# Attention probabilities turned by products with a diagonal of inverse sums, and outputs copied out

## What was changed

VectorE inverts each head's sums and multiplies the identity by them, which gives a diagonal matrix of 125 x 125 for each head (`scale`). TensorE turns each block by an ordinary product with that diagonal instead of a transposition, so the turned block comes out divided. The product that turned the inverses into rows, ScalarE's copy of them and their buffers go; VectorE copies the outputs where it multiplied them, and waits for the read-out itself. The turn waits for the diagonal of its head where it waited for the exponentials.

```diff
                     def turn(g):
                         qi = step(g)[0]
                         for hh in range(2):
-                            pe.wait_ge(exp_done, 2 * g + hh + 1)
+                            pe.wait_ge(scale_ready, 2 * g + hh + 1)
                             for t in range(qi + 1):
-                                ins = nc.tensor.transpose(S[0:P, at(g, hh) + t // 4, ...],
-                                                          prob[:, g % 2, hh, t * P:t * P + P], ident[0:P, 0:P])
+                                ins = nc.tensor.matmul(S[0:P, at(g, hh) + t // 4, ...],
+                                                       prob[:, g % 2, hh, t * P:t * P + P], scale[:, g % 2, hh, :],
+                                                       start=True, stop=True)
                             ins.then_inc(p_turned, 1)
                     def read_out(g):
...
-                        pe.wait_ge(cols_ready, g + 1)
-                        nc.tensor.matmul(O[:, (2 + g % 2) * P:(3 + g % 2) * P],
-                                         inv_cols[:, g % 2, :, :].rearrange("p h d -> p (h d)"), ident[0:P, 0:P],
-                                         start=True, stop=True)
...
                     def exps(g, hh):
...
-                            act.wait_ge(inv_ready, g - 1)
+                            act.wait_ge(inv_ready, 2 * (g - 2) + hh + 1)
...
-                    def inverse_row(g):
-                        act.wait_ge(o_done, g + 1)
-                        if g >= 2:
-                            act.wait_ge(o_taken, g - 1)
-                        nc.scalar.copy(inv_row[:, g % 2, :], O[:, (2 + g % 2) * P:(3 + g % 2) * P]
-                                       ).then_inc(row_ready, 1)
...
                     def invert(g):
-                        dve.wait_ge(exp_done, 2 * g + 2)
-                        nc.vector.reciprocal(tinv[:, g % 2, :], total[:, g % 2, :]).then_inc(inv_ready, 1)
-                        dve.wait_ge(inv_ready, g + 1)
-                        if g >= 2:
-                            dve.wait_ge(o_done, g - 1)
-                        nc.vector.tensor_copy(inv_cols[:, g % 2, :, :],
-                                              tinv[:, g % 2, :].unsqueeze(2).to_broadcast([P, 2, HD])
-                                              ).then_inc(cols_ready, 1)
+                        for hh in range(2):
+                            dve.wait_ge(exp_done, 2 * g + hh + 1)
+                            nc.vector.reciprocal(tinv[:, g % 2, hh:hh + 1], total[:, g % 2, hh:hh + 1]
+                                                 ).then_inc(inv_ready, 1)
+                            dve.wait_ge(inv_ready, 2 * g + hh + 1)
+                            if g >= 2:
+                                dve.wait_ge(p_turned, 2 * (g - 2) + hh + 1)
+                            nc.vector.tensor_scalar(scale[:, g % 2, hh, :], ident[0:P, 0:P], tinv[:, g % 2, hh:hh + 1],
+                                                    None, ALU.mult).then_inc(scale_ready, 1)

                     def take(g):
                         i, qi = g // STEPS, step(g)[0]
-                        dve.wait_ge(row_ready, g + 1)
-                        nc.vector.tensor_tensor(oT[:, i, qi * P:qi * P + P], O[:, (g % 2) * P:(g % 2) * P + P],
-                                                inv_row[:, g % 2, :], ALU.mult).then_inc(o_taken, 1)
+                        dve.wait_ge(o_done, g + 1)
+                        nc.vector.tensor_copy(oT[:, i, qi * P:qi * P + P], O[:, (g % 2) * P:(g % 2) * P + P]
+                                              ).then_inc(o_taken, 1)
```

More of the change, by code:

```diff
@@ L1170, in build @@
             tinv = sb("tinv", [P, 2, 2], F32, ctx)
-            inv_cols = sb("inv_cols", [P, 2, 2, HD], F32, ctx)
-            inv_row = sb("inv_row", [128, 2, P], F32, ctx)
+            scale = sb("scale", [P, 2, 2, P], F32, ctx)
             zero = sb("zero", [120, D], F32, ctx)
@@ L1191, in build @@
             w_in, w_high, w_low = ([sem(f"wp_{n}{k}") for k in range(3)] for n in ("in", "hi", "lo"))
-            (made, made_act, made_dve, s_done, high_ready, exp_done, inv_ready, cols_ready, row_ready, p_turned, pt_act, pt_dve,
+            (made, made_act, made_dve, s_done, high_ready, exp_done, inv_ready, scale_ready, p_turned, pt_act, pt_dve,
              o_done, o_taken, zero_ready, zeroed) = (
                 sem(n) for n in ("grains_made", "made_act", "made_dve", "s_done", "high_ready", "exps_in", "inv_ready",
-                                 "cols_ready", "row_ready", "p_turned", "pt_act", "pt_dve", "o_done", "o_taken", "zero_ready",
+                                 "scale_ready", "p_turned", "pt_act", "pt_dve", "o_done", "o_taken", "zero_ready",
                                  "zeroed"))
@@ L1332, in turn @@
                         for hh in range(2):
-                            pe.wait_ge(exp_done, 2 * g + hh + 1)
+                            pe.wait_ge(scale_ready, 2 * g + hh + 1)
                             for t in range(qi + 1):
-                                ins = nc.tensor.transpose(S[0:P, at(g, hh) + t // 4, (t % 4) * P:(t % 4) * P + P],
-                                                          prob[:, g % 2, hh, t * P:t * P + P], ident[0:P, 0:P])
+                                ins = nc.tensor.matmul(S[0:P, at(g, hh) + t // 4, (t % 4) * P:(t % 4) * P + P],
+                                                       prob[:, g % 2, hh, t * P:t * P + P], scale[:, g % 2, hh, :],
+                                                       start=True, stop=True)
                             ins.then_inc(p_turned, 1)
@@ L1450, in _ @@
                             evacuate(g // STEPS + 1, g % STEPS)
-                        if g >= 1:
-                            inverse_row(g - 1)
                         turned_first(g)
@@ L1455, in _ @@
                             split(g // STEPS + 2, SPLITS[g % STEPS])
-                    inverse_row(ALL - 1)
                 @block.vector
```

## The program it belongs to

```python
qkv = x @ qkv_w + qkv_b
q, k, v = split into 12 heads of 64
scores = einsum('bhqd,bhkd->bhqk', q, k) / sqrt(64)
scores = where(causal, scores, -1e30)
attn = softmax(scores, axis=-1)
y = einsum('bhqk,bhkd->bhqd', attn, v)
return y @ proj_w + proj_b
```

## The kernel as it stood

| | us |
|---|---|
| median of the runs | 4150.36 |
| profiled execution, its own time | 4149.73 |
| its span | 4148.2 |
| TensorE (PE) busy, whole span | 3314.4 |
| VectorE (DVE) busy, whole span | 2140.9 |
| ScalarE (ACT) busy, whole span | 1474.7 |
| first to last turn of the attention stage | 2010.4 to 2484.6 |

### One profiled run, no edit

One profiled execution on the slowest core, in us unless ns is written; L12 is line 12 of the kernel. 1 busy time (PEld: TensorE's weight loads), 2 busy tenths in 40 slices (PEclk: granted clock), 3 DMA queues, 4 the chain that ended last, 5 costly groups with the idle time before them and its releaser, 6 DMA issues. The chain is left out here.

```text
span 4148.2 us, 62009 instructions
## 1 busy us (share of the span) xinstructions
PE 3314.4 (80%) x22393; PEld 2877.5 (69%) x22393; DVE 2140.9 (52%) x3153; ACT 1474.7 (36%) x3333; POOL 843.5 (20%) x837
## 2 busy tenths in 40 slices
PE   2949987957679959901999985549999999999992
PEld 2948874527668835500878763439999999999992
DVE  4435547885355558877344441424544444535543
ACT  2014436862044438932344430113223223232220
POOL 1024445731044437711000000120000000000002
PEclk9979998978889979955999997669999999999996
DMA  2147766842267758802102102063434334433323
GB/s 105 57 146 225 229 211 215 305 140 90 76 211 224 224 167 297 300 33 90 46 16 69 37 1 108 1 198 122 135 117 145 130 107 152 138 123 130 122 96 123
DMA packets 226755, 566.65 MB, mean 137 GB/s; under 512 B 25053, under 2 KB 125601, under 8 KB 226464
## 3 DMA queue, kind: packets, MB, share of 16 engines
q0 software_dynamic: 68800, 312.74, 23.4%
q1 hardware_dynamic: 156153, 245.40, 17.9%
q10 hardware_dynamic: 1511, 4.50, 0.3%
HBM read 507.22 MB, written 55.30 MB: 136 GB/s over the span
## 5 line engine op out<-in xcount | busy, mean ns | idle before, releaser
L773 POOL DMA_INDIRECT gs<-hs_dram,src_item x682 | 666.5, 977 | 571.6 <-PE gnn_ L1023 238.1
L1062 PE MATMUL gnn_<-gs,oh 128*125 128x388 f32 x1400 | 465.6, 495 | 8.9 <-ACT gs L1104 6.4
L838 DVE TENSOR_TENSOR gs<-gs,gnn_ 128x776 f32<-128x776 f32 x314 | 302.2, 963 | 257.1 <-PE gnn_ L991 257.0
L1081 ACT ACTIVATE rz<-gnn_ 128x384 f32<-128x384 f32 x664 | 290.6, 489 | 381.7 <-PE gnn_ L1004 380.5
L1103 ACT ACTIVATE gs<-gs,exT 128x96 f32<-128x96 f32 x1400 | 402.2, 362 | 48.8 <-DMA gs<-hs_dram,src_item 43.9
L1875 PE MATMUL ring_<-xT_high,wf_high 128*128 128x390 f32 x1152 | 397.1, 345 | 14.2 <-DVE xT_low L2008 11.2
L1062 PEld LDWEIGHTS gnn_<-gs,oh 128*125 128x125 f32 x1400 | 252.8, 189 | 221.2 <-DVE oh L919 63.7
L1875 PE MATMUL accu_<-hid_high,wj_high 128*128 128x390 f32 x1152 | 400.0, 347 | 0.0
L1875 PE MATMUL ring_<-xT_high,wf_low 128*128 128x390 f32 x1152 | 394.9, 343 | 0.0
L1875 PE MATMUL ring_<-xT_low,wf_high 128*128 128x390 f32 x1152 | 394.4, 342 | 0.0
L1875 PE MATMUL accu_<-hid_high,wj_low 128*128 128x390 f32 x1152 | 393.3, 341 | 0.0
(11 more groups left out here) (346 smaller groups left out, 6024.4 us busy)
## 6 DMA issues: line engine op xcount, KB each, us to landing
wf<-in_L_ffn_exp_fc_w_dram SPq DMA_DIRECT2D x96, 768.0 KB, 6.0
wj<-in_L_ffn_exp_proj_w_dram SPq DMA_DIRECT2D x96, 768.0 KB, 4.4
gs<-hs_dram,src_item POOLq DMA_INDIRECT x682, 4.6
drow<-drel_dram SPq DMA_DIRECT2D x78, 125.0 KB
slot_in<-zero SPq DMA_DIRECT2D x1, 9360.0 KB, 51.8
xs<-slot_in POOLq DMA_DIRECT2D x8, 1152.0 KB
slot_out<-ys POOLq DMA_DIRECT2D x8, 1152.0 KB, 5.1
hs_dram<-x SPq DMA_DIRECT2D x20, 378.9 KB
```

Of the source, the lines that this page charges most:

```text
L773: nc.gpsimd.indirect_dma_start(out=gs[:, s, :], out_offset=None, in_=table, in_offset=bass.IndirectOffsetOnAxis(ap=at, axis=0)).then_inc(g ...
L838: nc.vector.tensor_tensor(to, to, ex_p[place_of[i] % 2][:, :, 0:W2], ALU.add).then_inc(z_ready, 1)
L1062: ins = nc.tensor.matmul(sums[r % SUMS][0:P, k, 0:W2], oh[:, o + u, :], gs[:, s + u, k * W2:k * W2 + W2], start=(u == 0), stop=(u == n - 1))
L1081: nc.scalar.activation(rz[:, i % 8, 384 * half:384 * half + 384], zt[n % 3][:, 0:384], ACT.Relu).then_inc(relu_done, 1)
```

## On the chip

Run time went up by 1.6%.

| | before | after |
|---|---|---|
| median, us (lowest to highest; 4 runs each) | 4149.19 (4140.79 to 4151.13) | 4210.93 (4207.47 to 4215.42) |
| span of the profiled execution | 4148.2 | 4213.9 |
| TensorE busy, whole span | 3314.4 | 3367.8 |
| ratio after to before, 95% interval | | 1.0157 (1.0141 to 1.0173) |

A forecast was written before the change was run, and what follows sets the result against it. The prediction took TensorE to bound the attention stage over five of six pairs. Second passes 73, less 4 hidden, less 14 for removed products, plus 7 for the diagonal's wait, less 3, gave 4150 + 59 = 4209 us, range 4185 to 4236.

The forecast's parts named there:

- sum of 59 us: Whole kernel: 73 - 4 - 14 + 7 - 3 = 59 us, added to 4150 for 4209 us.
- TensorE bounds the stage in five of six pairs: Attention stage: TensorE busy 77.05 of 80 us at full clock; in the last pair, without grains, 59.58 of 80.
- Two passes for a product, one for a transposition: Turn on TensorE: 660 second passes of 0.11 us, about 73 us added, nearly all on TensorE's path.
- 4 of them hidden in the last pair: Turn in the last pair: its sixth of the second passes, 12 us, may hide in part, say 4 us.
- 60 products of 0.32 us, counted as 14 us: Removed products for the inverses: 19 us, counted as 14 because a shorter read-out in places only lengthens TensorE's wait for exponentials.
- 3 us from shorter waits of the engines that copy: VectorE and ScalarE lose a wait on each other before copying the turned blocks, giving back perhaps 3 us.
- The wait for the diagonal, 0.45 us in some 30 steps, half hidden: Turn: about 0.45 us behind the exponentials in some 30 of 60 steps, half hidden by the first head's longer turn: 7 us.
- The strongest way to the other side: Turn: second pass costs almost nothing, keeping the first's weights; about 4135 us. Chances: 0.04 faster by over 0.3%, 0.03 within.

## Review

### Why the time rose by the second pass, and what the prediction had right and wrong

The main cause is the second pass: a float32 product of 125 x 125 leaves two records on TensorE where a transposition of the same block leaves one, each 0.11 us after the last, and there are 660 such products. With that pass alone added to the kernel before, it took 1.016 times as long (1.0145 to 1.0176), 66 us; the whole change took 1.0157 times as long (1.0141 to 1.0173), 65 us. With the transposition put back into the changed kernel, behind everything else that the change did (the diagonals were made and waited for, but not used), it took 1.0000 times as long (0.9989 to 1.0010).

The forecast was 4209 us, of a sum of 59 us on 4150; the median was 4210.93 us against 4149.19. By its terms:

- **That TensorE bounds the stage in five of six pairs.** It did: a pair of heads grew from 82.6 to 92.9 us, and TensorE's busy time in it from 79.2 to 88.6 us, both at the full granted clock.
- **Two passes for a product, one for a transposition; 73 us added, 4 of them hidden in the last pair: 69 us.** The 660 new records are there (1320 against 660), and 20 blocks took 4.63 us against 2.45. With the product in place of the transposition and nothing else changed it was 66 us, with an interval from 60 to 73. That 4 us of it hide in the last pair is not borne out: that pair grew by 8.2 us where its 110 passes of 0.109 us would be 12.0, but at unlike clocks (0.92 and 0.98); between two profiles with like clocks there (0.97 and 0.98), both without the wait for the diagonal, the pass made it 10.6 us longer (63.0 to 73.6). On the records, the Trainium skill, "FP8 and Floating Point Precision", section "TensorE Precision Notes", says that true FP32 takes 4 passes through the array. This trace shows two records for each product; as an estimate by that page, four passes of 125 columns at 2.4 GHz, one column a cycle, are 0.21 us, and the trace has 0.22 us for the two records together, so each record would hold two passes. The Trainium skill, "TensorE: Matmul & The Clock Gate", section "Terms", calls the transpose mode 4 times faster for FP32; in this kernel the turn with it was 1.9 times faster (2.45 against 4.63 us), and the measurement decides.
- **Removed: 60 products of 0.32 us, counted as 14 us, and 3 us from shorter waits of the engines that copy.** This term was too large: together 17 us were expected, and with the transposition kept and the turn waiting for the exponentials as it used to, the kernel was only 0.23% faster than before (0.13 to 0.33%), 9.5 us. With the product turn the same removal gave 0.36%, about 15 us give or take 10, so the times alone do not settle its size under the long turn; the traces, one of each kernel, give 2.1 us in each pair with grains (94.5 to 92.4) and 1.5 in the last, 12 us. They also show where some of the rest went. The removed product had stood between the last grain and the read-out. Without it the weight loads of the read-outs find 13.7 us of idle time in 45 places, where there had been 0.4 us in 2, and a read-out begins 0.28 us after the last grain record where the product had begun 0.19 us after it and the read-out 0.32 us after that. A removed product was thus worth 0.23 us, not 0.32, in the steps in which it was worth anything (nine of ten in a pair with grains, which fits the 2.0 us from 82.7 to 80.7); that it used to cover the start of a weight load is how these rows are read, no run took it by itself. Where the turn waits for the exponentials it only made that wait longer (1.30 us against 1.02 at the same step of the last pair). The 3 us from the engines that copy are not to be seen: TensorE's own waits for their copies stayed the same, 22.6 us in 34 waits before, 23.3 us in 34 after.
- **The wait for the diagonal, 0.45 us in some 30 steps, half hidden: 7 us.** The delay is 0.5 us, but it meets TensorE in only 12 waits, one in each of five pairs and the rest in the last pair, and is hidden in none of them: 6 us (19.4 us of waiting in 12 places against 13.4 in 11, with the short turn). The times say 9 us (1.0000 against 0.9977 times before) with the short turn and about 14 us with the long one, the latter with an interval that reaches from about 4 to 23 us. The count of steps and the hiding were wrong, the product of the two nearly right. What lies beyond the 6 us is in the last pair: with the short turn it ran 74.7 us at a granted clock of 0.82 with the wait and 63.2 us at 0.97 without it, with the long turn 82.6 us at 0.90 and 73.6 us at 0.98, in one profile each.

So the sum of 59 us was a little short of what came, 62 us by the medians and 65 by the ratio. Two misses went the same way: up to 7 us too much was taken off for what was removed, and 2 to 7 us too little added for the wait. The second pass, 69 us expected and 66 measured, may have gone the other way by 3, but its interval holds both. That the forecast came within 2 us of the median is in part luck, as the runs of each kernel scatter by 8 to 10 us. The strongest way to the other side, a second pass that costs almost nothing, did not happen: 20 second records added 2.18 us to a turn, 0.109 us each, and every one of the 1320 records has a weight load of its own, so the trace shows no pass that kept the weights of the one before. With the exponentials and diagonals in bf16, one record for each block and the rest of the change as it stands, the kernel took 0.9963 times as long as before (0.9948 to 0.9977): the order by itself is worth nothing (1.0000 times before with the transposition), and the gain there came with records that follow one another by 0.06 us instead of 0.11.

Open is how much of the wait's price is the clock of the last pair: that was read from profiles, and no run changed it by itself.

### What to carry to other kernels

Before a transposition is replaced by a product, count the records of a product of the same type and shape that the trace already holds, against its calls: here 120 for 60 beside 660 for 660; that count, times the 0.11 us between records, gave 73 us where 66 were measured. Work removed from the bounding engine is worth the time by which its successor starts earlier, not its own duration: look at what else that successor waits for, and at whether a later wait of the same step takes it back.

### What the runs showed of the hardware beyond that

The granted clock in the last pair, where TensorE has no grains to fill its waits, was lower in the kernels with the longer wait before the turn. With waits for the exponentials of 0.8 to 1.5 us, four kernels had 0.92, 0.98, 0.97 and 0.98 there; with waits for the diagonal of mostly 1.8 to 2.0 us, three had 0.90, 0.82 and 0.78. Each is one profile, the three also differ in how busy the turn keeps TensorE, and the kernel before had stretches at half clock too. In the kernel after, the windows around one such turn show how it looks:

```profile
2498.00:2499.00 1.00, 0.87 (x7) 0.89 0.00 0
2499.00:2500.00 1.00, 1.00 (x6) 0.50 0.06 16
2500.00:2501.00 1.00, 1.00 (x7) 0.50 0.00 0
2501.00:2502.00 1.00, 1.00 (x7) 0.50 0.00 0
2502.00:2503.00 1.00, 0.65 (x5) 0.91 0.00 0
```

```profile
2498.13 4.52 PE L1335 MATMUL S_<-scale,x 125*125 125x125 f32 x24 [1.98 <-DVE scale L1498]
```

After 1.98 us of idle the turn starts near full clock and then runs some 3 us at 0.50, the lower of the two levels (1.2 GHz); its 24 records take 4.52 us, where the same turn took 2.88 in the run that added the second pass alone. The length of the wait does not decide it by itself: of the five turns in this pair behind waits of 1.83 to 2.02 us, three took longer than there (3.39, 4.52 and 4.96 us against 2.45, 2.88 and 3.32) and two as long (4.19 and 3.75). A wait of half a microsecond more, on an engine that has nothing else to do, can so come with a loss greater than itself; that it is the cause was not shown.

The other point is the spacing of records: 125 x 125 blocks follow one another at 0.11 us in float32, transposition or half a product alike, and at 0.06 us in bf16.
